# Weight and token loads in other pieces, more probability buffers and another order of small steps in a fused gate, attention, gate kernel

### What is the reference?

```python
x = x + 0.5 * ffn(layernorm(x))      # softmax gate, top 2 of 8 experts, rank 16 each
q, k, v = (rope(u @ wq), rope(u @ wk), u @ wv)   # u = layernorm(x), 16 heads of 128
attn = where(k_pos > q_pos - 1024 and k_pos <= q_pos, q k^T / sqrt(128), -inf)
x = x + (softmax(attn) @ v) @ wo
x = x + 0.5 * ffn(layernorm(x))
```

### What does the change do?

wq is loaded as 16 pieces of 512 rows by 512 columns, all of one column quarter first, into three buffers; the first two loads are issued at the end of phase A's own queue, and a query quarter waits for its own four pieces. Pass b1 and the first two tiles of pass b2 use five buffers of probabilities. The 8 loads of wo become 16, in other slots. A tile of `un` is loaded in four pieces, in the slots of heads 1 to 4, where it was one load at head 1. In pass b2, a part of the output projection is put ahead of the transposing and gate products, and two ScalarE copies are put ahead of the exponent.

```diff
+        self.p += [self.xu[1][:, 512 * j:512 * j + 512].bitcast(BF16) for j in range(2)]
+        self.wqs = [self.xu[0][:], self.xu[1][:], v(12288, 4096).bitcast(F32)]
...
+def p_slot(K, R, n):
+    n1 = 8 * (R.NQ + 2)
+    if n < n1:
+        return K.p[n % 5], K.t_p[n % 5], n // 5
+    return K.p[(n - n1) % 3], K.t_r[(n - n1) % 3], (n - n1) // 3
...
@@ pe_q
-        if g == 0:
-            e.wait_ge(S.cast_qa, 8)
-            e.wait_ge(S.cast_qd, 8)
+        if i == 0:
+            e.wait_ge(S.cast_qa, 2 * k + 2)
+            e.wait_ge(S.cast_qd, 2 * k + 2)
...
@@ pe_phase_b2
+            c0, c1, c2 = (9, 11, 16) if h % 2 else (0, 2, 9)
+            if h < 6 and o2:
+                pe_o(e, K, R, i - 2, 1 + h // 2, c0, c1)
             if f3 and h < 2:
                 pe_x3(e, K, R, i - 3, h, n)
...
-                pe_o(e, K, R, i - 2, 1 + h // 2, 9 * (h % 2), 9 + 7 * (h % 2))
-            if h >= 6 and o1:
-                pe_o(e, K, R, i - 1, 0, 10 * (h % 2), 10 + 6 * (h % 2))
+                pe_o(e, K, R, i - 2, 1 + h // 2, c1, c2)
+            if h == 6 and o1:
+                pe_o(e, K, R, i - 1, 0, 0, 4)
             if h == 6 and f3:
                 pe_c_b(e, K, R, i - 3, n)
+            if h == 6 and o1:
+                pe_o(e, K, R, i - 1, 0, 4, 10)
+            if h == 7 and o1:
+                pe_o(e, K, R, i - 1, 0, 10, 16)
...
+WQBUF = (0, 1, 2, 0, 1, 2, 0, 1, 2, 0, 1, 0, 1, 0, 1, 0)
...
@@ act_phase_b2
-            if att:
-                act_exp(e, K, R, a, h)
             if h == 2 and f3:
...
+            if h == 6 and f3:
+                act_c(e, K, R, R.NT + i - 3, region(K, n + 1)[:, 0:128])
+            if att:
+                act_exp(e, K, R, a, h)
...
-            if h == 6 and f3:
-                act_c(e, K, R, R.NT + i - 3, region(K, n + 1)[:, 0:128])
...
@@ load_wo: half the columns' rows of a load, 16 loads
-    j, x = divmod(n, 2)
+    j, x = divmod(n, 4)
...
@@ pool_phase_b1, pool_phase_b2
-            if a == R.NQ - 1 and h in (0, 3, 6):
-                load_wo(e, K, R, h // 3)
+            if a == R.NQ - 1 and h % 2 == 0:
+                load_wo(e, K, R, h // 2)
...
-            if i == 0 and h in (1, 3, 6):
-                load_wo(e, K, R, 3 + h // 3)
-            if i == 1 and h in (0, 3):
-                load_wo(e, K, R, 6 + h // 3)
+            if i == 0 and h % 2 == 0:
+                load_wo(e, K, R, 4 + h // 2)
+            if i == 1:
+                load_wo(e, K, R, 8 + h)
...
@@ sp_phase_a, sp_wq
+        if f == R.NT - 1:
+            sp_wq(e, K, R, 0)
+            sp_wq(e, K, R, 1)
...
-    e.dma_start(out=K.xu[c % 2][:], in_=K.wqd[c * 128:(c + 1) * 128, :]).then_inc(K.ld_wq[c % 2], 16)
+    qd, g = divmod(j, 4)
+    e.dma_start(out=K.wqs[b].rearrange("p (c w) -> p c w", c=4),
+                in_=K.wqd[g * 512:(g + 1) * 512, qd * 512:(qd + 1) * 512].rearrange(
+                    "(c p) w -> p c w", p=128)).then_inc(K.ld_wq[b], 16)
...
@@ sp_phase_b1
-            if h == 1 and a + 2 < R.NQ:
-                sp_un_load(e, K, a + 2)
+            if 1 <= h <= 4 and a + 2 < R.NQ:
+                sp_un_load(e, K, R, a + 2, h - 1)
```

More of the change, by code:

```diff
@@ L86 @@
     "ld_cst", "eps", "ld_tab", "ld_ga", "ld_bs", "ld_x0", "ld_x1",
-    "ld_s0", "ld_s1", "ld_s2", "ld_s3", "cast_w", "ld_wv3", "ld_wq0", "ld_wq1",
+    "ld_s0", "ld_s1", "ld_s2", "ld_s3", "cast_w", "ld_wv3", "ld_wq0", "ld_wq1", "ld_wq2",
     "cast_qa", "cast_qd", "cast_o", "ld_wo0", "ld_wo1", "ld_wo2", "ld_wo3",
@@ L96 @@
     "x_mm", "x_ev", "t_xn", "t_un", "t_k0", "t_k1", "t_k2", "t_q0", "t_q1", "t_q2", "t_q3",
-    "t_p0", "t_p1", "t_p2",
+    "t_p0", "t_p1", "t_p2", "t_p3", "t_p4", "t_r0", "t_r1", "t_r2",
     "o_t0", "o_t1", "o_t2",
@@ L207, in __init__ @@
         self.ld_s = (S.ld_s0, S.ld_s1, S.ld_s2, S.ld_s3)
-        self.ld_wq = (S.ld_wq0, S.ld_wq1)
+        self.ld_wq = (S.ld_wq0, S.ld_wq1, S.ld_wq2)
         self.cast_q = (S.cast_qa, S.cast_qd)
@@ L226, in __init__ @@
         self.t_q = (S.t_q0, S.t_q1, S.t_q2, S.t_q3)
-        self.t_p = (S.t_p0, S.t_p1, S.t_p2)
+        self.t_p = (S.t_p0, S.t_p1, S.t_p2, S.t_p3, S.t_p4)
+        self.t_r = (S.t_r0, S.t_r1, S.t_r2)
     def bank(self, b, c0=0, c1=512):
@@ L341, in last_use, with p_landed @@
     return ph * R.NQ + min(t + 8, R.NT - 1) - R.OFF
+def p_slot(K, R, n):
[3 more added lines that the diff above has]
+    return K.p[(n - n1) % 3], K.t_r[(n - n1) % 3], (n - n1) // 3
+def p_landed(e, K, R, n):
+    _, sem, k = p_slot(K, R, n)
+    e.wait_ge(sem, 16 * (k + 1))
 def o_left(e, K, quad):
@@ L524, in pe_q @@
     if c0 == 0:
-        if g == 0:
-            e.wait_ge(S.cast_qa, 8)
-            e.wait_ge(S.cast_qd, 8)
-        e.wait_ge(K.ld_un[i % 2], 16 * (i // 2 + 1))
+        if i == 0:
+            e.wait_ge(S.cast_qa, 2 * k + 2)
+            e.wait_ge(S.cast_qd, 2 * k + 2)
+        e.wait_ge(K.ld_un[i % 2], 64 * (i // 2 + 1))
         if g >= 2:
@@ L604, in pe_av @@
         n = 8 * a + h
-        e.wait_ge(K.t_p[n % 3], 16 * (n // 3 + 1))
+        p_landed(e, K, R, n)
         if full:
@@ L644, in pe_o @@
     if c0 == 0:
-        e.wait_ge(K.ld_wo[qd], 32)
+        e.wait_ge(K.ld_wo[qd], 64)
         if g >= 2:
@@ L864, in dve_front, with wq_before, cast_wq @@
     dve_ln2(e, K, R, f)
[L867 to L873, removed]
+WQBUF = (0, 1, 2, 0, 1, 2, 0, 1, 2, 0, 1, 0, 1, 0, 1, 0)
+def wq_before(j):
+    same = [i for i in range(j) if WQBUF[i] == WQBUF[j]]
+    return same[-1] if same else None
+def cast_wq(e, K, R, j):
+    qd, g = divmod(j, 4)
+    b = WQBUF[j]
+    e.wait_ge(K.S.kv_mm, k_unit(R, R.NT - 1, 3) + 1)
+    e.wait_ge(K.ld_wq[b], 16 * len([i for i in range(j + 1) if WQBUF[i] == b]))
+    return K.w1[:, qd * 8192 + g * 2048:qd * 8192 + g * 2048 + 2048], K.wqs[b]
 def dve_phase_a(e, K, R, own):
@@ L919, in dve_phase_a @@
             dve_ln2(e, K, R, f)
-    for c in range(1, NCH, 2):
-        out, src = cast_wq(e, K, R, c)
+    for j in range(1, NCH, 2):
+        out, src = cast_wq(e, K, R, j)
         e.tensor_copy(out, src).then_inc(K.S.cast_qd, 1)
@@ L975, in dve_o @@
     if i < 2 and qd == 0:
-        e.wait_ge(K.cast_q[i], 8)
+        for sem in K.cast_q:
+            e.wait_ge(sem, 8)
+    if i == 1 and qd == 0:
+        for j in (3, 4):
+            e.wait_ge(K.t_p[j], 16 * count(8 * (R.NQ + 2), j, 5))
     if i >= 2:
@@ L1225, in act_exp @@
     e.wait_ge(S.a_max, n + 1)
-    if n >= 3:
-        e.wait_ge(K.t_p[n % 3], 16 * (n // 3))
-    e.activation(K.p[n % 3][:, 0:w], K.ps[:, (n % 2) * 1024:(n % 2) * 1024 + w], AF.Exp,
+    p, sem, k = p_slot(K, R, n)
+    if k >= 1:
+        e.wait_ge(sem, 16 * k)
+    elif sem in K.t_r:
+        j = K.t_r.index(sem)
+        e.wait_ge(K.t_p[j], 16 * count(8 * (R.NQ + 2), j, 5))
+    e.activation(p[:, 0:w], K.ps[:, (n % 2) * 1024:(n % 2) * 1024 + w], AF.Exp,
                  bias=K.nm[:, n % 4:n % 4 + 1],
@@ L1349, in load_wo @@
         e.wait_ge(K.S.cast_o, 256)
-    o = j * 8192 + x * 4096
-    e.dma_start(out=K.w1[:, o:o + 4096].rearrange("p (c w) -> p c w", c=8),
-                in_=K.wob[j][:, x * 8:(x + 1) * 8, :]).then_inc(K.ld_wo[j], 16)
+    o = j * 8192 + x * 2048
+    e.dma_start(out=K.w1[:, o:o + 2048].rearrange("p (c w) -> p c w", c=4),
+                in_=K.wob[j][:, x * 4:(x + 1) * 4, :]).then_inc(K.ld_wo[j], 16)
 def pool_st_k(e, K, t, qd):
@@ L1689, in sp_phase_a, with sp_wq, sp_un_load @@
             sp_un(e, K, R, f)
-def sp_wq(e, K, R, c):
+        if f == R.NT - 1:
+            sp_wq(e, K, R, 0)
+            sp_wq(e, K, R, 1)
+def sp_wq(e, K, R, j):
     S = K.S
-    if c >= 2:
-        e.wait_ge(K.cast_q[c % 2], c // 2)
-    else:
-        e.wait_ge(S.ln_ap, 2 * R.NT)
-    e.dma_start(out=K.xu[c % 2][:], in_=K.wqd[c * 128:(c + 1) * 128, :]).then_inc(K.ld_wq[c % 2], 16)
-def sp_un_load(e, K, i):
+    i, b = wq_before(j), WQBUF[j]
+    if i is not None:
+        e.wait_ge(K.cast_q[i % 2], i // 2 + 1)
+    elif b < 2:
+        e.wait_ge(S.ln_ap, 2 * R.NT)
+    else:
+        e.wait_ge(S.t_xn, 16 * (R.NT - G))
+        e.wait_ge(S.t_un, 16 * (R.NT - G))
+        e.wait_ge(S.g_mm, R.NT)
+    qd, g = divmod(j, 4)
+    e.dma_start(out=K.wqs[b].rearrange("p (c w) -> p c w", c=4),
+                in_=K.wqd[g * 512:(g + 1) * 512, qd * 512:(qd + 1) * 512].rearrange(
+                    "(c p) w -> p c w", p=128)).then_inc(K.ld_wq[b], 16)
+def sp_un_load(e, K, R, i, qd):
     S = K.S
@@ L1705, in sp_un_load @@
         e.wait_ge(S.q_mm, 4 * (i - 1))
-    e.dma_start(out=K.unTB[i % 2], in_=K.unTs[i]).then_inc(K.ld_un[i % 2], 16)
+    elif i == 1:
+        e.wait_ge(K.cast_q[0], 5)
+    else:
+        e.wait_ge(S.t_xn, 16 * (R.NT - G))
+    e.wait_ge(K.st_un[(R.OFF + i) % G], 16 * (i // G + 1))
+    e.dma_start(out=K.unTB[i % 2][:, qd * 512:(qd + 1) * 512],
+                in_=K.unTs[i][:, qd * 512:(qd + 1) * 512]).then_inc(K.ld_un[i % 2], 16)
 def sp_q(e, K, R, i, qd):
@@ L1729, in sp_p @@
         e.wait_ge(S.av_mm, (n - PTB) // 2 + 1)
```

(9 more changed lines are left out.)

### Where does the old version spend its time?

One profiled execution on the slowest core, in us unless ns is written; L12 is line 12 of the kernel. 1 busy time (PEld: TensorE's weight loads), 2 busy tenths in 40 slices (PEclk: granted clock), 3 DMA queues, 4 the chain that ended last, 5 costly groups with the idle time before them and its releaser, 6 DMA issues.

```text
span 1643.6 us, 30784 instructions; the slowest of 8 cores (1627.8 to 1643.6 us)
## 1 busy us (share of the span) xinstructions
PE 1395.8 (85%) x8836; PEld 729.5 (44%) x8836; DVE 910.1 (55%) x1860; ACT 696.9 (42%) x1428; POOL 396.4 (24%) x789
## 2 busy tenths in 40 slices
PE   2559899999999996888989999837899898989983
PEld 1224344444444442444445555423555454555541
DVE  4554424664655621345567777713567777676742
ACT  3456212222222123344555555623665655556541
POOL 0011213123122211111114444521111233333311
PEclk9889999999999998899999999957999999999996
DMA  8799927899999568468999999997999999998751
GB/s 263 239 259 281 187 68 182 167 163 196 153 181 180 140 214 293 112 147 167 177 195 180 202 193 187 199 211 204 153 205 208 192 194 195 186 196 185 172 133 70
DMA packets 494716, 305.20 MB, mean 186 GB/s; under 512 B 431536, under 2 KB 441776, under 8 KB 489168
## 3 DMA queue, kind: packets, MB, share of 16 engines
q1 hardware_dynamic: 441648, 171.73, 54.6%
q0 software_dynamic: 40224, 106.23, 25.3%
q10 hardware_dynamic: 12672, 25.17, 4.8%
HBM read 155.34 MB, written 65.60 MB: 134 GB/s over the span
## 4 chain that ended last, share of the span: by engine, by line
PE 49%; DMA 17%; SPq 14%; issue 7%; DVE 6%; ACT 5%; POOL 0%; ACTq 0%; DVEq 0%; POOLq 0%
PE ps_all L431 23%; SPq L1617 13%; PE ps_all L656 11%; DMA work<-work 9%; DMA xu<-wq 4%; PE ps_all L611 3%; PE ps_all L577 3%; PE ps_all L532 3%; ACT work L1228 3%; DMA xu<-x_ext 2%; DVE nm L942 2%; PE ps_all L368 2%; PE ps_all L671 1%; DMA w<-wv 1%; PE ps_all L661 1%
## 5 line engine op out<-in xcount | busy, mean ns | idle before, releaser
L431 PE MATMUL ps_all<-w,work 128*128 128x512 bf16 x2304 | 521.0, 385 | 17.9 <-ACT w L1103 14.8
L1228 ACT ACTIVATE work<-ps_all,nm 128x1024 bf16<-128x1024 f32 (+7 forms) x288 | 273.2, 949 | 371.4 <-DVE nm L942 194.8
L942 DVE TENSOR_REDUCE nm<-ps_all 128x1 f32<-128x1024 f32 (+7 forms) x288 | 292.6, 1016 | 142.7 <-PE ps_all L588 125.5
L431 PEld LDWEIGHTS ps_all<-w,work 128*128 128x128 bf16 x2304 | 226.3, 99 | 294.4 <-issue 35.4
L532 PE MATMUL ps_all<-w,work 128*128 128x512 bf16 x1152 | 273.7, 382 | 19.4 <-DVE w L922 19.4
L656 PE MATMUL ps_all<-w,work 128*128 128x512 bf16 x1152 | 276.9, 384 | 3.2 <-DMA work<-work 2.9
L577 PE MATMUL ps_all<-w,work 128*128 128x512 bf16 (+3 forms) x520 | 139.1, 346 | 51.7 <-ACT work L1228 29.8
L743 DVE BATCH_NORM_STATS2 stat<-xu 128x6 f32<-128x512 f32 x216 | 144.4, 689 | 46.0 <-DMA xu<-x_ext 30.5
L611 PE MATMUL ps_all<-w,work 128*128 128x128 bf16 x1856 | 137.3, 222 | 34.7 <-POOL work L1473 17.7
L532 PEld LDWEIGHTS ps_all<-w,work 128*128 128x128 bf16 x1152 | 107.5, 98 | 133.6 <-issue 24.0
L656 PEld LDWEIGHTS ps_all<-w,work 128*128 128x128 bf16 x1152 | 109.4, 99 | 118.0 <-issue 9.0
(11 more groups left out here) (83 smaller groups left out, 1380.1 us busy)
## 6 DMA issues: line engine op xcount, KB each, us to landing
xu<-x_ext SPq DMA_DIRECT2D x18, 1024.0 KB, 7.0
tab<-x_ext SPq DMA_DIRECT2D x72, 256.0 KB, 4.7
y<-work POOLq DMA_DIRECT2D x72, 256.0 KB, 4.2
xu<-wq SPq DMA_DIRECT2D x16, 1024.0 KB, 6.2
w<-wk ACTq DMA_DIRECT2D x12, 1024.0 KB, 9.8
w<-wv ACTq DMA_DIRECT2D x12, 1024.0 KB, 8.0
unT_s<-work POOLq DMA_DIRECT2D x18, 512.0 KB, 4.2
kT_s<-work POOLq DMA_DIRECT2D x72, 128.0 KB, 2.3
```

What stands on the lines that cost most here:

```text
L431: i = e.matmul(K.bank(kv_bank(r)), K.unT[t % G][:, c * 128:(c + 1) * 128], K.w(w, qd, c), start=(c == 0), stop=(c == NCH - 1))
L942: e.reduce_max(K.nm[:, n % 4:n % 4 + 1], reg[:, 0:128 * len(kv)], axis=AX, negate=True).then_inc(S.a_max, 1)
L1228: e.activation(K.p[n % 3][:, 0:w], K.ps[:, (n % 2) * 1024:(n % 2) * 1024 + w], AF.Exp, bias=K.nm[:, n % 4:n % 4 + 1], accum_out=K.sums[:, ...
```

### How long did it take before?

| what | value |
|---|---|
| time, median of 3 runs | 1649.42 us |
| the profiled execution: its own time, and span of its slowest core (core 2) | 1645.17 us, 1643.6 us |
| spans of the 8 cores | 1627.8 to 1643.6 us |
| busy share: TensorE (PE), VectorE (DVE), ScalarE (ACT), GpSimd (POOL) | 85%, 55%, 42%, 24% |
| chain that ended last: PE, DMA, SyncE queue (SPq), DVE, ACT | 49%, 17%, 14%, 6%, 5% |
| busy share of the 16 DMA engines, 800 to 900 us and 1200 to 1300 us | 0.99, 0.98 |
| core 1, 1100 to 1200 us: PE busy, granted clock, DMA rate | 50.62 us, 0.66, 229 GB/s |

### What happened to the run time?

New time over old: 0.9865, so faster.

The kernel after takes 1627.73 us (median of 4 runs) where the kernel before took 1650.13 us beside it: ratio 0.9865, 95% interval 0.9821 to 0.9909. It is faster, by 1.35%, a little less than half of what was forecast. In some executions the cores of one die run at a lower granted clock and take some per cent longer (1715.78 us is one of the kernel after); ratios, intervals, mean spans and tables leave these out. The profiled execution took 1624.5 us; its slowest core (core 5) has a span of 1622.7 us.

What follows compares the result with a forecast made beforehand. TensorE was taken to bound the kernel over most of its span, but not in the two places where most of the change acts. Terms of 20, 15 and 12 us sum to 47 off 1649: 1602 us, 1580 to 1627 in 8 of 10 cases.

Steps and rivals of the forecast that it cites:

- the 20 us of wq: Change to pass b1: TensorE's 19.39 us wait for wq's last piece goes; 20 us off on both roles, all on the path.
- The four-piece token loads and the five buffers in the steady part of pass b1: Steady part of pass b1: counted as nothing, since TensorE is at 96% there.
- The change of passes, 15 us: Pass b1 to b2: spread wo loads and five transposes in flight remove a third of some 48 us extra idling, 15 us.
- The moved steps, 12 us: Pass b2's steady part: three TensorE waits, 41 us over the pass, are mostly covered, part given back; 12 us off.
- The other side that was named: Both passes held by DMA engines (share 0.97 to 0.98), only wq's 20 us left, 1629 us; within 2% had 0.23.

### Why was the prediction half right?

The forecast took 47 us off 1649 us: 20 for wq at the change to pass b1, 15 for the change of passes and 12 for the moved steps in pass b2. That gave 1602 us, with 1580 to 1627; measured were 1627.73 us against 1650.13, just outside. The direction was right, the size was not: 22 us instead of 47.

**The main cause** is one loss on each role, and the time is that of the slowest core. The odd cores got 1.6 of the 20 us of wq, since a load of keys took the place of the wait; the even cores gave 16 us back in pass b1, to the token loads that the forecast counted as nothing. Mending either alone left the time where it was (medians of 1626.75 and 1629.48 us); with both mended three executions took 1609.74 to 1620.87 us, 0.9763 of before's time (0.9634 to 0.9891), where the forecast is 0.971.

**The step that failed first: the 20 us of wq "on both roles, all of it on the path".** It was read from an even core alone. On the even cores it holds: the stage from the last value product to the first maximum of pass b1 fell from 37.7 to 17.5 us. On the odd cores it went from 39.9 to 38.3. An odd core must read nine tiles of keys back from device memory before its first score. By the program that load begins when the value products have ended, because the keys go where wv lies, and when the last values have landed in device memory. Before, this ran beside the wait for wq (19.16 us on core 1) and the queries (16.09 us), and the keys came in no earlier than they were needed: on three of the four odd cores the first scores waited 0.7 to 1.4 us for them, and on the fourth the ninth tile landed 0.33 us ahead of them. With wq earlier the odd core's queries begin 20 us earlier and are followed by a wait of 20.53 us for keys. The key loads do begin earlier (768.4 us on core 1, 781.5 before), but from the first issue to the landing of the ninth they take 28.2 to 30.0 us on the four odd cores, where they took 18.7 to 20.8.

Three runs bear this out. With the wq part alone on the kernel before, the even cores' mean span fell by 25 us and the odd cores' rose by 2, and the time fell by 0.5% only. With nothing changed in the kernel after but that all keys are loaded ahead of the values, the nine tiles were in within 14.2 to 15.3 us, the wait on core 1 fell to 7.04 us and the odd cores' mean span from 1618.5 to 1607.2 us. And with each token tile loaded in one piece besides, the odd cores stood at 1604.2 us.

**The other step that failed: "The four-piece token loads and the five buffers in the steady part of pass b1 I count as nothing".** For the buffers that was nearly right: going back to three moved the mean spans by 2.5 and 3.9 us. For the token loads it was wrong on the even cores. With each token tile loaded in one piece again, pass b1 of the even cores took 394.7 us instead of 410.5, and their mean span fell by 16 us, from 1614.7 to 1598.6. The argument was that TensorE is busy for 96% of the time there. That was one window of 100 us; over the whole of pass b1 it was busy for 357.9 of 401.2 us, 89%. And a share of busy time does not bound what a new wait can cost. In the first 100 us of that pass on core 2 the chain that ended last lay to 68.7% in SyncE's issuing of transposes before the change, and to 60.1% after it: the pieces went into the queue that most of the chain ran through. Its rows show how it came about; core 2 of the kernel after, in the tile that ends near 697 us (start, us, what; L1765 loads a piece, L1659 issues a transpose):

```profile
684.17 0.47 SPq L1765 DMA_DIRECT2D work<-unT_s  x1
684.80 1.18 SPq L1659 DMA_TRANSPOSE work<-work  x1
686.13 0.47 SPq L1765 DMA_DIRECT2D work<-unT_s  x1
686.75 2.51 SPq L1659 DMA_TRANSPOSE work<-work  x2
689.41 0.47 SPq L1765 DMA_DIRECT2D work<-unT_s  x1
689.98 2.50 SPq L1659 DMA_TRANSPOSE work<-work  x2
692.64 0.47 SPq L1765 DMA_DIRECT2D work<-unT_s  x1
```

The pieces stand between transposes, each of which takes the queue 1.2 us to issue, and the fourth leaves 8.5 us behind the first; the queue is never idle for over 0.2 us in between, so a piece waits for the issuing ahead of it. TensorE's timeline of the same tile:

```profile
694.63 0.27 PE L629 MATMUL ps_all<-w,work 128*128 128x128 bf16 x2 [4.33 <-DMA work<-work]
...
697.47 4.43 PE L550 MATMUL ps_all<-w,work 128*128 128x512 bf16 x10 [1.90 <-DMA work<-unT_s]
```

It waits until 697.47 us for the token tile, shortly after a wait of 4.33 us for probabilities, and the ten query matmuls then take 443 ns each, at a granted clock of 0.50, the lower of the clock's two levels (1.2 GHz); at 1.00, the higher one (2.4 GHz), ten took 2.32 us in the tile before. So the stretch right behind the two waits cost 2 us more. Over pass b1 the granted clock of the even cores fell from 0.98 to 0.95 with the change and came back to 0.97 with token tiles in one piece.

There is a second way in which the pieces could cost: four issues of 0.47 us take the queue 1.9 us for a tile, where one load of the whole tile took some 0.5 us. How much of the 16 us is the lateness of the fourth piece and how much the longer issuing was not separated; both go with the pieces. That five buffers, which let TensorE run further ahead of this queue, are what brings the lateness out was not tried: no run had the pieces with three buffers.

**Why mending either loss alone shows nothing.** The two sit on different roles. With the keys loaded ahead of the values the odd cores were at 1607.2 us and the even ones at 1616.9; with token tiles in one piece the even ones at 1598.6 and the odd ones at 1620.2. The times, 1626.75 and 1629.48 us, are those of the unmended kernel, 1627.73. With both mended the roles stood at 1600.8 and 1604.2 us.

**The change of passes, 15 us** (a third of the idle time there, by wo in smaller loads and five buffers). The first two tiles of pass b2 got shorter by 10.3 us on the even cores and 4.4 on the odd; the term was right in kind and too large, above all for the odd cores. These read ten tiles of keys and ten of values back there, where an even core reads two; whether that is why was not tried. The five buffers carry about 2 us of it on the even cores and nothing on the odd (41.4 against 43.3 us with three, 57.0 against 56.3). The rest stays when they are taken away and is not there with wq alone (48.2 us on the even cores) or with the moved steps alone (48.7), so that the wo loads are the likeliest source. That is by exclusion; they were not run alone.

**The moved steps, 12 us.** From the third tile of pass b2 to the start of the last one, the even cores gained 11.1 us and the odd ones, with four tiles fewer, 5.5; with the steps alone on the kernel before, 6.2 and 8.9. In the profiles of the other four kernels that hold the steps it is 6.5 to 9.0 us on the even cores and 0.5 to 3.6 on the odd. So the term was right in kind and too large, more so on the odd cores. Of its three waits on core 2 the two ahead of the scores (10.9 and 4.1 us in 300 us) are gone, and the one for the transposing grew from 12.6 to 16.5 us.

**The other side that was named**, 1629 us because the DMA engines hold both passes, has the measured time almost exactly, but by luck and not for its reason. In the two places that this reason would have left unmoved, the change of passes and pass b2, the even cores got 10.3 and 11.1 us shorter, and the 20 us that it kept for wq did not reach the odd cores.

### What carries over to other kernels?

Where cores have roles, work out each term of a sum on the slowest core of every role: a wait that is removed counts only up to the next thing that comes in beside it, and on the odd cores that was a load which ended as late as the wait did. When a mended loss does not move the time, look at the spans by role before the theory is dropped: two losses on two roles hide each other. A high busy share of one engine is no reason to count new work in another engine's queue as nothing; see first which queue the chain runs through. A load that is cut into pieces and spread over later slots of an in-order queue arrives when its last piece does, so count from that slot to its use, with all that the queue must issue ahead of it.

### What did the runs show of the hardware?

The loads of keys on core 1 began 13 us earlier after the change than before (768.4 us against 781.5) and took longer: issue to landing 10.1 us in the median and 15.7 at most, against 6.5 and 9.4. With all keys issued ahead of the values, where they alternate in the other two kernels, the same loads of 256 KB landed in 4.4 us in the median. These are the lines of the kernel before, of the kernel after, and of the latter with the keys first, in this order, one run in each fence (keys into their ring of buffers, 760 to 800 us on core 1; ns of one issue, first and last issue, us to landing):

```profile
L1448 POOL DMA_DIRECT2D w<-kT_s x10: 537/537/1079, 781.5 to 796.3; - x10
...
DMA to landing us min/median/max: 3.9/6.5/9.4
```

```profile
L1490 POOL DMA_DIRECT2D w<-kT_s x10: 537/538/542, 768.4 to 787.2; - x10
...
DMA to landing us min/median/max: 3.8/10.1/15.7
```

```profile
L1490 POOL DMA_DIRECT2D w<-kT_s x11: 537/537/714, 771.8 to 799.1; - x11
...
DMA to landing us min/median/max: 3.8/4.4/5.7
```

Beginning a set of loads earlier did not bring it in earlier by as much: the ninth tile landed at 796.99 us instead of 802.32. Which of the other transfers in flight (values, transposes of the queries, the last of wq) made the difference between the first two was not separated.
